# Mamba encoder with a mixture of experts: the third channel block's convolution and the steps at which the next group's projections are made

**Profiler page.** One profiled execution on the slowest core, in us unless ns is written; L12 is line 12 of the kernel. 1 busy time (PEld: TensorE's weight loads), 2 busy tenths in 40 slices (PEclk: granted clock), 3 DMA queues, 4 the chain that ended last, 5 costly groups with the idle time before them and its releaser, 6 DMA issues. The chain is left out here.

```text
span 1222.9 us, 18513 instructions
## 1 busy us (share of the span) xinstructions
PE 1014.3 (83%) x6422; PEld 915.5 (75%) x6422; DVE 1021.6 (84%) x1024; ACT 779.6 (64%) x2092; POOL 565.0 (46%) x192
## 2 busy tenths in 40 slices
PE   3978779898897979788897798965899449999997
PEld 2856668777776867787786787855788339999996
DVE  2668999999999999999999999899975665665563
ACT  0377998798869869787977986875461103333332
POOL 1003555455445454545545545444542056666664
PEclk8967899999988999999899899887888659999999
DMA  8240332223322223222233222330341912223232
GB/s 196 62 158 1 108 123 77 76 83 108 116 79 76 77 84 137 88 76 79 77 99 131 76 77 76 104 117 31 128 127 31 290 36 41 40 39 42 43 40 26
DMA packets 40454, 106.21 MB, mean 87 GB/s; under 512 B 10413, under 2 KB 27583, under 8 KB 32190
## 3 DMA queue, kind: packets, MB, share of 16 engines
q1 hardware_dynamic: 30718, 95.60, 24.3%
q0 software_dynamic: 9520, 9.61, 5.5%
q10 hardware_dynamic: 144, 0.07, 0.0%
HBM read 96.01 MB, written 8.44 MB: 85 GB/s over the span
## 5 line engine op out<-in xcount | busy, mean ns | idle before, releaser
L1417 POOL TENSOR_TENSOR work<-work 128x1974 f32<-128x1974 f32 x96 | 417.6, 4351 | 511.4 <-DVE work L1110 511.4
L502 ACT ACTIVATE work<-acts,negA 128x140 f32<-128x140 f32 x1536 | 474.0, 399 | 31.9 <-DVE work L1103 31.7
L1103 DVE TENSOR_TENSOR_SCAN work<-work,px 128x2256 f32<-128x2256 f32 x96 | 465.2, 4846 | 13.9 <-ACT work L502 11.7
L764 PE MATMUL px<-work,ident 128*128 128x141 f32 x2672 | 372.2, 300 | 6.1 <-POOL work L1417 6.0
L764 PEld LDWEIGHTS px<-work,ident 128*128 128x128 f32 x2672 | 364.2, 206 | 8.5 <-POOL work L1417 8.0
L1090 DVE TENSOR_TENSOR px<-acts,work 128x2256 f32<-128x2256 f32 x96 | 241.0, 2511 | 2.9
L677 PE MATMUL pg<-xT,work 96*128 (+1 forms) x360 | 105.8, 441 | 25.8 <-ACT acts L459 14.7
L1401 POOL DMA_INDIRECT out<-acts,xp_w x43 | 88.5, 2058 | 75.4 <-DMA out<-acts,xp_w 65.1
L677 PEld LDWEIGHTS pg<-xT,work 96*128 96x128 f32 x360 | 70.7, 206 | 46.9 <-issue 30.8
L757 PE MATMUL px<-acts,diagD 128*128 128x141 f32 x192 | 49.0, 341 | 68.0 <-DVE acts L1128 68.0
L631 ACT ACTIVATE acts<-pg,acts 128x128 f32<-128x128 f32 x132 | 38.9, 365 | 103.1 <-PE pg L954 103.1
(11 more groups left out here) (165 smaller groups left out, 1097.0 us busy)
## 6 DMA issues: line engine op xcount, KB each, us to landing
work<-bc_rows SPq DMA_DIRECT2D x64, 1128.0 KB, 8.4
work<-in_W2b SPq DMA_DIRECT2D x8, 579.0 KB, 10.3
work<-in_W1T SPq DMA_DIRECT2D x8, 576.0 KB, 9.7
work<-in_patches SPq DMA_DIRECT2D x1, 2304.0 KB, 23.2
out<-h SPq DMA_DIRECT2D x1, 1440.0 KB
normalised<-acts SPq DMA_DIRECT2D x2, 480.0 KB
work<-in_patches SPq DMA_DIRECT2D x1, 768.0 KB, 8.0
work<-in_b SPq DMA_DIRECT2D x8, 96.0 KB, 11.0
```

Of the source, the lines that this page charges most:

```text
L502: last = nc.scalar.activation(rows[:, n, t0:t1], delta[:, s, m, b * L + t0:b * L + t1], ACT.Exp, scale=negA[:, d, m, n:n + 1])
L764: end = nc.tensor.matmul(dst, ident[:, :], X[:, k % 3, n * L:(n + 1) * L], start=False, stop=(n == cm - 1), skip_group_check=True)
L1103: nc.vector.tensor_tensor_scan(x, dec, add, 0.0, ALU.mult, ALU.add).then_inc(scan_d, 1)
L1417: nc.gpsimd.tensor_tensor(x, x, bc[:, b % 2, 1, 0:o], ALU.mult).then_inc(hc_pool, 1)
```

**Starting point.**

- median of 3 runs: 1229.4 us (1225.34 to 1230.72)
- the profiled execution: 1224.97 us, span 1222.9 us
- TensorE (PE) busy: 1014.3 us, 83% of the span
- VectorE (DVE) busy: 1021.6 us, 84%
- ScalarE (ACT) busy: 779.6 us, 64%
- GpSimd (POOL) busy: 565.0 us, 46%
- mean granted TensorE clock: 0.897

**Computes.**

```python
# x: 16 sequences of 141 tokens, 192 wide; d_inner = 384, 16 states
u, z = split(x @ in_w.T)
u_c = depthwise causal convolution of u over time, 4 taps per channel
u = silu(u_c + conv_b)
dt, B, C = split(u @ xproj_w.T)
delta = softplus(dt @ dt_w.T + dt_b)
dA, dBu = exp(delta * A), delta * B * u
h = dA * h + dBu;  y = sum over states of h * C      # for every time step
y = (y + u * D) * silu(z)
out = y @ out_w.T                                    # forward + flipped backward
```

**Change tried.** The convolution of block 2 moves from ScalarE and VectorE to TensorE, so that all three blocks have diagonals (CP = 3). The array diag_conv keeps two slots, and block 2 takes the slot of block 0 again, so ScalarE writes the diagonals block by block. The projections, output projections and copies move to other steps; each step now has work ahead of sum_states and work behind it, and ScalarE has copies that belong to either. The additions of the output projection to h go from steps 3 (part 0) and 5 (part 1) to steps 0 and 2, and softplus_add from step 9 to step 8.

```diff
@@ -43,7 +43,7 @@
 GTILES = GT // TP
-CP = 2
+CP = MD
 KI = GB * MD
@@ -109,7 +109,7 @@
         diagD = sb("diagD", [128, 2, MD, 128])
-        diag_conv = sb("diag_conv", [128, CP, 4, 128])
+        diag_conv = sb("diag_conv", [128, 2, 4, 128])
         upad = sb("upad", [128, MD, GB, PADL])
@@ -415,39 +415,28 @@
                 act.wait_ge(u_mm, MD * it + m + 1)
-                if m < CP:
-                    need(act, conv_mm, CP * (it - 1) + m + 1)
-                else:
-                    need(act, conv_d, it)
+                need(act, conv_mm, CP * (it - 1) + m + 1)
                 nc.scalar.activation(upad[:, m, :, 3:3 + L].rearrange("p (a b) t -> p a b t", a=2),
...
-            def first_tap(it, s, d):
-
-                m, o = CP, 0 if d == 0 else 6
+            def conv_taps(it, d, m):
+
+                need(act, conv_mm, CP * (it - 1) + m + 1 if m < 2 else CP * it + m - 1)
+                if CP > 2 and m == 0:
+                    need(act, conv_mm, CP * it)
+                for k in range(4):
+                    last = nc.scalar.activation(diag_conv[:, m % 2, k, :], ident[:, :], ACT.Copy, scale=conv_w[:, d, m, k:k + 1])
+                last.then_inc(taps_rdy, 1)
+
+            def copy_conv(it, s, d, m, src=pg):
+
+                act.wait_ge(conv_mm, CP * it + m + 1)
                 need(act, du_d, it - 1)
-                need(act, dA_rdy, KI * (it - 1))
-                act.wait_ge(u_cp, MD * (it + 1))
-                nc.scalar.activation(delta[:, s, m, :].rearrange("p (b t) -> p b t", b=GB), upad[:, m, :, o:o + L], ACT.Identity,
-                                     bias=chan[:, d, 0, m:m + 1], scale=conv_w[:, d, m, 0:1]).then_inc(tap_act, 1)
-
-            def conv_taps(it, d):
-
-                need(act, conv_mm, CP * it)
-                for m in range(CP):
-                    for k in range(4):
-                        last = nc.scalar.activation(diag_conv[:, m, k, :], ident[:, :], ACT.Copy, scale=conv_w[:, d, m, k:k + 1])
-                last.then_inc(taps_rdy, 1)
-
-            def copy_conv(it, s, d, m, src=pg):
-
-                act.wait_ge(conv_mm, CP * it + m + 1)
                 nc.scalar.activation(halves(delta[:, s, m, :]), src[:, :, 0:HG], ACT.Identity, bias=chan[:, d, 0, m:m + 1]).then_inc(c_cp, 1)
...
                 act.wait_ge(c_cp, CP * (it + 1))
-                act.wait_ge(conv_d, it + 1)
                 need(act, op_mm, 2 * (it - 1))
@@ -503,39 +492,47 @@
-            def early_steps(it, k, e):
-
-                if k == 0:
+            def copies_behind(it, k, e):
+
+                if k == 1:
                     copy_u(it + 1, 0)
-                    conv_taps(it + 1, e)
-                if k == 1:
-                    copy_u(it + 1, 1)
+                if k == 2:
                     copy_u(it + 1, 2)
-                    first_tap(it + 1, e, e)
+                if k == 4:
+                    copy_conv(it + 1, e, e, 2)
+                if k == 6:
+                    copy_dt(it + 1, e, e, 0)
+                if k == 7:
+                    copy_dt(it + 1, e, e, 2)
+                if k == 8:
+                    copy_z(it + 1, e, 0)
+                if k == 9:
+                    copy_z(it + 1, e, 1)
+
+            def copies_ahead(it, k, e):
+
+                if k < 2:
+                    if k == 1:
+                        copy_u(it + 1, 1)
+                    conv_taps(it + 1, e, k)
                 if k == 2:
                     copy_conv(it + 1, e, e, 0)
+                    conv_taps(it + 1, e, 2)
                 if k == 3:
...
-
-            def late_steps(it, k, e):
-
+                if k == 4:
+                    silu_u(it + 1, e)
                 if k == 5:
-                    silu_u(it + 1, e)
+                    copy_dbl(it + 1)
                 if k == 6:
-                    copy_dbl(it + 1)
+                    copy_dt(it + 1, e, e, 1)
                 if k == 7:
-                    copy_dt(it + 1, e, e, 0)
-                    copy_dt(it + 1, e, e, 1)
+                    softplus_exp(it + 1, e)
                 if k == 8:
-                    copy_dt(it + 1, e, e, 2)
-                    softplus_exp(it + 1, e)
+                    softplus_ln(it + 1, e)
                 if k == 9:
-                    softplus_ln(it + 1, e)
-                    copy_z(it + 1, e, 0)
-                if k == 10:
-                    copy_z(it + 1, e, 1)
+                    copy_z(it + 1, e, 2)
                 if k == 11:
-                    copy_z(it + 1, e, 2)
                     silu_z(it + 1, e)
@@ -560,10 +557,10 @@
                             continue
-                        early_steps(it, k, e)
-                        if begins(it) and k == 4:
+                        copies_behind(it, k, e)
+                        copies_ahead(it, k, e)
+                        if begins(it) and k == 3:
                             silu_z(0, 0)
-                        late_steps(it, k, e)
@@ -587,7 +584,8 @@
             act.wait_ge(ld_w[0], 16 * 7)
-            conv_taps(0, 0)
+            conv_taps(0, 0, 0)
+            conv_taps(0, 0, 1)
             root(3, 128, NT - ET + 2, ET - 2)
@@ -595,9 +593,10 @@
             copy_u(0, 2, pair[0])
-            first_tap(0, 0, 0)
             copy_conv(0, 0, 0, 0, pair[1])
+            conv_taps(0, 0, 2)
             copy_conv(0, 0, 0, 1, pair[0])
+            copy_conv(0, 0, 0, 2, pair[1])
             silu_u(0, 0)
@@ -679,12 +678,14 @@
-            def proj_u(g, d, m):
+            def proj_u(g, d, m, prev):
                 it = 2 * g + d
-                if m == 0:
+                if m > 0:
+                    pe.wait_ge(u_cp, MD * it + m)
+                elif prev:
+                    pe.wait_ge(h_add, 2 * it - 3)
+                else:
                     pe.wait_ge(z_cp, MD * it)
-                else:
-                    pe.wait_ge(u_cp, MD * it + m)
                 in_proj(g, d, m, pg).then_inc(u_mm, 1)
@@ -695,19 +696,21 @@
-            def conv(it, d, m, dst=pg):
-
+            def conv(it, d, m, dst=pg, prev=False):
+
+                pe.wait_ge(taps_rdy, CP * it + m + 1)
                 if m == 0:
-                    pe.wait_ge(taps_rdy, it + 1)
                     pe.wait_ge(u_cp, MD * it + (2 if begins(it) else 3))
-                elif begins(it):
+                elif m == 1 and begins(it):
                     pe.wait_ge(u_cp, 3)
+                elif m == 1 and prev:
+                    pe.wait_ge(h_add, 2 * (it - 1))
                 else:
-                    pe.wait_ge(c_cp, CP * it + m)
+                    pe.wait_ge(c_cp, CP * it + (m - 1 if begins(it) else m))
                 for half in range(2):
...
                         o = k if d == 0 else 6 - k
-                        last = nc.tensor.matmul(dst[:, half, 0:HG], diag_conv[:, m, k, :],
+                        last = nc.tensor.matmul(dst[:, half, 0:HG], diag_conv[:, m % 2, k, :],
                                                 upad[:, m, 2 * half:2 * half + 2, o:o + L], start=(k == 0), stop=(k == 3))
@@ -804,35 +807,35 @@
-            def early_inputs(it, n, e, k, late, prev):
-
-                if k == 0 and not late:
-                    proj_u(*n, 0)
-                if k == 0 and late:
-                    proj_u(*n, 1)
-                if k == 1 and late:
-                    proj_u(*n, 2)
-                if k in (1, 2) and late:
-                    conv(it + 1, e, k - 1)
-                if prev and k == 3 and late:
-                    pe.wait_ge(c_cp, CP * (it + 2))
+            def inputs_ahead(it, n, e, k, prev):
+
+                if prev and k == 0:
+                    pe.wait_ge(z_cp, MD * (it + 1))
                     out_proj(it - 1, e, 0)
-                if prev and k == 4 and late:
-                    pe.wait_ge(h_add, 2 * it - 1)
+                if k == 1:
+                    proj_u(*n, 1, prev)
+                if k in (2, 3):
+                    conv(it + 1, e, k - 2, prev=prev)
+                if k == 5:
+                    xproj(*n)
+                if k == 6:
+                    dt_proj(*n, 1)
+                if k == 9:
+                    proj_z(*n, 2)
+
+            def inputs_behind(it, n, e, k, prev):
+
+                if k in (0, 1):
+                    proj_u(*n, 2 * k, prev)
+                if prev and k == 2:
+                    pe.wait_ge(c_cp, CP * (it + 1) + 1)
                     out_proj(it - 1, e, 1)
-
-            def late_inputs(n, k, late):
-
-                if k == 5 and late:
-                    xproj(*n)
-                if k == 6 and late:
-                    dt_proj(*n, 0)
-                if k == 7 and not late:
-                    dt_proj(*n, 1)
-                if k == 7 and late:
-                    dt_proj(*n, 2)
-                if k >= 8 and k < 11 and late:
-                    proj_z(*n, k - 8)
+                if k == 3:
+                    conv(it + 1, e, 2)
+                if k in (5, 6):
+                    dt_proj(*n, 2 * (k - 5))
```

(54 more changed lines are left out.)

**Outcome.** Change in run time: +5.9%.

The changed kernel took 1300.22 us (median of 4 runs, 1295.34 to 1302.99) against 1227.37 us before (median of 4 runs): a ratio of 1.059, 95% interval 1.0542 to 1.0639. The profiled execution took 1302.99 us with a span of 1301.2 us. It is slower by 73 us, and the forecast was 1216 us.

The account below looks back on a forecast made before the run. The prediction took VectorE to bound the stage of the eight items: 1229.4 us, minus 16.9 us of convolution work, plus 4 us of new waits, gives about 1216 us, with 1205 to 1230 us as the range.

Parts of the forecast that it names:

- VectorE's waits would grow by some 4 us in all: In the loop, tighter sharing of pg adds some 4 us of VectorE waits; additions to h change step, not length.
- The chain that the prediction did follow, at the third convolution: Second convolution waits for the addition to h, third for the second's copy, then Silu (1.61 us), then step 5's decays.
- TensorE's price for the third convolution: Eight more matmuls an item on TensorE, priced at 2 us an item, 14 us over seven items.
- That most of TensorE's new work would be hidden in its gaps: Work ahead of sum_states fills TensorE's 68.0 us of waits for px, hiding most of the 14 us.
- The operations taken from VectorE: Block 2's three convolution operations leave VectorE: 804 ns each, 21 in seven items inside the loop, 16.9 us saved.
- The first item's convolution, ahead of the loop: The eighth set, ahead of the loop: a serial TensorE and ScalarE chain replaces VectorE's work; given no gain.
- The way to the other side: Serial chain delays VectorE 2.5 us an item at step 5's scan or a batch's finish, 17.5 us over seven: 1231 us.

**Why the prediction was wrong.**

The change made the kernel slower by 73 us (1227.4 to 1300.2 us, ratio 1.059), where 1216 us was forecast.

**The main cause is the new order of the steps, not the moved convolution.** The new steps put the output projection of the previous item ahead of the projections to u, in the one PSUM pair (pg) that all of them share. With block 2's convolution put back on ScalarE and VectorE and all else at the new steps the kernel took 1277.2 us, 50 us more than before. With the convolution on TensorE and all else at the old steps it took 1249.6 us, 22 us more.

**The step that failed: that VectorE's waits would grow by some 4 us in all, with nothing for the additions to h, of which the prediction said only that they change their step.** Ahead of scans, of the products that end a batch and of the additions to h VectorE's waits grew from 17 to 108 us in the scan stage, which is more than the whole loss.

The chain that the prediction had not followed is this one. The output projection is added to h only behind a scan of 4.85 us. Only then is pg free, and projection, copy, projection and copy follow one after the other, with the sums of step 1 and the decays of step 2 behind them: VectorE waited 6.6 us in step 1 of the third item. In step 2 it waited 2.2 us more for the second part of the output projection, which TensorE makes behind a convolution of 4.07 us and the sums. With part 0 of that projection left out the kernel took 1270.8 us, with both parts left out 1248.4 us. So the two gave back 29 and 22 us, of which their additions are 5.6 and 3.3 us. TensorE's work for them, 4.06 and 2.1 us an item, went too, so these 52 us are bounds for what a better place would give. With the second projection to u moved behind the sums, the wait of step 1 only changed its place, to the next scan and to the next addition, and the kernel took 1328.1 us: it is a chain, not one bad place.

The chain that the prediction did follow, at the third convolution, was mis-sized. It had half a microsecond an item. The changed kernel waited 5.8 us an item in steps 4 and 5; with the third convolution put back on VectorE 2.8 us of them were left, so that convolution's share is about 3 us.

**The rest of the loss was separated by runs only in part.** Without both parts of the output projection 22 us over the kernel before stay, and the moved convolution is among them. The trace shows two things in them. ScalarE stands still for 4.2 us in step 2, since it is to copy a convolution right behind the copy that feeds it, and the decays of step 3 come 2.4 us late. And the first item, which has no output projection behind it at all, takes 112.7 instead of 102.8 us; it takes 112.6 us also with the third convolution put back, so this comes with the new steps.

**TensorE's price for the third convolution, 2 us an item from "sixteen took 3.97 us", was wrong by a factor of two.** The source has eight matmuls a block, and each leaves two records. The sixteen records are one block. For the seven blocks in the loop TensorE's lines for the diagonals grew by 28.8 us (62.2 to 91.0), not 14.

**That most of TensorE's new work would be hidden in its gaps was right as to where and wrong as to the result.** TensorE's wait for VectorE to empty px, the sums, fell from 68.0 to 26.4 us in the scan stage. But these gaps are at other steps than the convolution: in the third item before the change in steps 4 and 10, where the convolutions stand in steps 1 to 3. At the old steps the third convolution made VectorE wait 5.1 us an item for the output projection; with that addition moved to a later place, 4.0 us came back at the sums, and the kernel took 1237.6 us, still 1.0% above. The 2.4 us an item that VectorE saves do not pay for that. At the new steps 2.2 us of them were no saving at all: VectorE's convolution had stood where it now waits 2.2 us for the output projection.

**The operations taken from VectorE** were sized well: it has 1000 instructions instead of 1024, and the 24 that went took 804 ns each, 16.9 us in the loop as forecast and 2.4 us ahead of it. Its busy time fell by 14.5 us only. The records of instructions that follow without a pause overlap by up to 0.1 us (a scan until 328.63, the addition from 328.57); some 45 new waits that end such overlaps make up for most of the other 4.8 us, as an estimate.

**The first item's convolution, ahead of the loop, was given nothing,** and that missed some 4 us: ahead of the loop TensorE makes the third convolution in 3.97 us ahead of the projections to z, with nothing beside it. The first scan starts at 95.46 instead of 90.99 us. Single profiles differ here: over all kernels it started between 91.56 and 95.46 us with the third convolution ahead of the loop, and at 89.03 and 90.99 us without.

**The way to the other side** that was named, 2.5 us an item by a serial chain at the scan of step 5 or at the end of a batch, had a part of the mechanism: the scan of step 5 waited 2.46 us, and with the third convolution put back 1.06 us. It took this for the only chain; the waits of the third item together were 12.9 us more than before.

**The clock made the chain longer, and the prediction had no term for it.** Where TensorE had waited for the addition (0.49 us busy of 3), its granted clock fell to 0.51, the lower of its two levels, and two projections took 3.74 and 4.10 us. In the fifth item, where TensorE waited 0.40 us for the addition instead of 2.51 and the clock stayed at the higher level, they took 2.16 and 2.14 us, and VectorE's wait in step 1 was 2.02 us instead of 6.59, though the chain began at the same time after the scan. So the clock costs up to 4.6 us an item. With 2.02 us in all six items the waits of step 1 would be 18 us shorter, which is an estimate of the clock's part in this chain. The mean granted clock went from 0.897 to 0.879. The Trainium skill, page "TensorE: Matmul & The Clock Gate", section "HAM oscillation — how this bites in real kernels", tells of a kernel that starts every tile at the lower level because TensorE waits, there for a transfer, ahead of each; here the wait is the one for the addition, in five of the six items.

**What to carry to other kernels.**

When several products share one PSUM buffer, write down the order of its owners with the engine that empties each, and add up the whole round, with the operation that the emptying engine must finish first (here a scan of 4.85 us). Be wary of a product that the bottleneck engine empties and that stands ahead of products other engines are waiting for; here it was worth up to 29 us. Give an engine some other work (here 4.9 us of decays) between a copy and the copy that depends on it; here ScalarE stood still for 4.2 us. Work taken from the bottleneck engine saves nothing where that engine then waits at the same place; here 2.2 of 2.4 us went so. And before a matmul cost is taken from a timeline, its records are to be counted against the calls in the source.

**What the runs showed of the hardware.**

A matmul of this kernel, with both operands float32, leaves two records in the trace: the change adds eight calls in each of eight items, and TensorE's records went from 6422 to 6550, 128 more. Eight such calls of 128x128 by 282 columns took 3.97 us at full granted clock. A group of eight records of a projection took 2.06 us at full granted clock and 4.10 us at half. In the five items where TensorE waited 2.36 to 3.87 us for the addition, the projection behind it took 2.91 to 4.00 us; in the one where it waited 0.40 us, it took 2.16 us at a granted clock of 1.00.
